# Four attention blocks on one core: in head slots with up to three tiles the values come before the chunk, and shifts come behind the values

### Which function is being tuned?

```python
def head_block(x, ...):                      # layers 0 and 1 (layer 1 adds xn, not x, and has biases)
    xn = group_norm(x)                       # 16 or 32 groups, mean and variance over tokens and group
    q, k, v = split(xn @ w_qkv)              # per head 16 channels
    p = softmax(q @ k.T / 4)                 # 1024 x 1024 for each of 8 heads of 8 images
    return (p @ v) @ w_out + b_out + x
def full_block(x, ...):                      # layer 2 (layer norm) and layer 3 (group norm)
    h = norm(x)
    p = softmax((h @ wq + bq) @ (h @ wk + bk).T / sqrt(128))
    return x + (p @ (h @ wv + bv)) @ wp + bp
```

### Which lines change?

In the patterns for slots with a chunk and up to three tiles, V comes before C. At V, shifts are issued behind the values and not in front of them, in every slot that moves its shifts to V. A second pass marks what follows values directly, or follows something marked, as `by_columns`; before, only what precedes values was marked. The norm's last step (`apply`) is on GpSimd before and after.

```diff
-    CHUNK_PATTERNS = {0: "PPCV", 1: "TPPCV", 2: "TPTPCV", 3: "TPTPTCV", 4: "TPTCUTPTV"}
+    CHUNK_PATTERNS = {0: "PPVC", 1: "TPPVC", 2: "TPTPVC", 3: "TPTPTVC", 4: "TPTCUTPTV"}
...
                 elif step == "V":
-                    order += shifts
-                    order += ([("values", n - 1, 0, 2)] if len(values) == 2 else values) + ends
+                    order += ([("values", n - 1, 0, 2)] if len(values) == 2 else values) + shifts + ends
...
             if (c[0] == "shift" or c[0] == "chunk" and c[1] in COLUMNS) and (
                     follows[0] == "values" or follows in self.by_columns):
                 self.by_columns.add(c)
+        for c, after in zip(on_tensor, on_tensor[1:]):
+            if (after[0] == "shift" or after[0] == "chunk" and after[1] in COLUMNS) and (
+                    c[0] == "values" or c in self.by_columns):
+                self.by_columns.add(after)
```

### Where does the old version spend its time?

One profiled execution on the slowest core, in us unless ns is written; L12 is line 12 of the kernel. 1 busy time (PEld: TensorE's weight loads), 2 busy tenths in 40 slices (PEclk: granted clock), 3 DMA queues, 4 the chain that ended last, 5 costly groups with the idle time before them and its releaser, 6 DMA issues.

```text
span 2281.7 us, 41605 instructions
## 1 busy us (share of the span) xinstructions
PE 2145.4 (94%) x16748; PEld 1152.1 (50%) x16748; DVE 1687.5 (74%) x3104; ACT 1445.8 (63%) x1698; POOL 408.4 (18%) x541
## 2 busy tenths in 40 slices
PE   5999999999999999999999999999999998999999
PEld 3444343444633367333763347533475334745888
DVE  6899898889688866787668876788767866772433
ACT  1577676776477754777458774577646875477554
POOL 3102201220121311112120221203111030021131
PEclk7899999999999999999999999999999999999999
DMA  5404133140312213040230402204040050000000
GB/s 136 87 9 92 41 67 73 32 93 3 68 37 60 35 29 74 11 82 13 52 61 2 94 2 60 54 2 94 2 87 17 2 88 7 6 6 1 5 6 19
DMA packets 48590, 97.45 MB, mean 43 GB/s; under 512 B 7824, under 2 KB 10640, under 8 KB 48272
## 3 DMA queue, kind: packets, MB, share of 16 engines
q1 hardware_dynamic: 48400, 94.81, 20.0%
HBM read 55.98 MB, written 37.75 MB: 41 GB/s over the span
## 4 chain that ended last, share of the span: by engine, by line
PE 73%; DVE 19%; issue 4%; ACT 2%; POOL 1%; DMA 1%; SPq 0%; POOLq 0%; ACTq 0%; DVEq 0%
PE outs L1339 17%; PE work L1285 16%; DVE part_max L1077 14%; PE outs L1379 10%; PE pairs L1357 8%; PE pairs L1313 6%; PE pairs L1201 5%; PE work L1210 5%; PE pairs L1210 3%; PE work L1207 1%; DVE o_turn L1089 1%; DVE stats L1015 1%; ACT probs L966 1%; DVE neg_max L1109 1%; DVE oT L1104 1%
## 5 line engine op out<-in xcount | busy, mean ns | idle before, releaser
L1077 DVE TENSOR_REDUCE part_max<-work 128x1 f32<-128x512 f32 x2048 | 1283.2, 681 | 228.2 <-PE work L1285 223.1
L966 ACT ACTIVATE probs<-pairs 128x1024 f32<-128x1024 f32 x1024 | 1004.8, 1022 | 375.3 <-PE pairs L1313 362.9
L1285 PE MATMUL work<-k_stack,q_stack 62*128 62x512 f32 x2048 | 726.4, 461 | 31.9 <-DVE part_max L1077 26.1
L1313 PE MATMUL pairs<-q_stack,k_stack 64*128 64x512 f32 x2048 | 604.0, 438 | 11.1 <-DMA q_stack<-shift_parts 9.4
L1285 PEld LDWEIGHTS work<-k_stack,q_stack 62*128 62x128 f32 x2048 | 316.5, 187 | 552.8 <-DVE part_max L1077 407.9
L1339 PE MATMUL outs<-probs,v_heads 128*32 128x256 f32 (+1 forms) x5448 | 588.6, 497 | 6.8 <-DVE o_turn L1089 6.7
L1109 DVE TENSOR_REDUCE neg_max<-pairs 128x1 f32<-128x1024 f32 x128 | 156.6, 1224 | 254.7 <-PE pairs L1357 254.6
L1313 PEld LDWEIGHTS pairs<-q_stack,k_stack 64*128 64x128 f32 x2048 | 273.6, 186 | 61.1 <-ACT probs L966 38.6
L973 ACT ACTIVATE probs<-pairs,neg_max 128x1024 f32<-128x1024 f32 x128 | 142.6, 1114 | 244.8 <-DVE neg_max L1109 244.8
L1379 PE MATMUL outs<-v_full,probs 128*128 128x128 f32 x2048 | 258.4, 279 | 4.8 <-issue 4.8
L1379 PEld LDWEIGHTS outs<-v_full,probs 128*128 128x128 f32 x2048 | 241.3, 192 | 37.4 <-issue 34.2
(11 more groups left out here) (126 smaller groups left out, 1121.2 us busy)
## 6 DMA issues: line engine op xcount, KB each, us to landing
k_scratch<-parts SPq DMA_DIRECT2D x64, 256.0 KB
q_scratch<-parts SPq DMA_DIRECT2D x64, 256.0 KB
k_stack<-k_scratch SPq DMA_DIRECT2D x64, 256.0 KB, 6.9
q_stack<-q_scratch SPq DMA_DIRECT2D x64, 256.0 KB, 9.8
k_stack<-k_scratch SPq DMA_DIRECT2D x64, 128.0 KB, 8.5
q_stack<-q_scratch SPq DMA_DIRECT2D x64, 128.0 KB, 10.7
q_stack<-shift_parts SPq DMA_DIRECT2D x256, 4.0 KB
tmp<-x SPq DMA_DIRECT2D x7, 512.0 KB, 3.5
```

Source lines behind the costliest of these rows:

```text
L966: nc.scalar.activation(probs[:, plan.prob[u], 2 * n:2 * n + 2, :], pairs[:, plan.half["pair", t], :, :], ACT.Exp, scale=HEAD_SCALE).then_i ...
L1077: nc.vector.tensor_reduce(part_max[:, r % 2, column:column + 1], bank_of(("tile", r, n)), AX_X, ALU.max, negate=True).then_inc(tile_max, 1)
L1285: nc.tensor.matmul(bank_of(("tile", r, n)), qs[rows, i, a, heads, P * t:P * (t + 1)], ks[rows, i, keys, heads, :], start=True, stop=True). ...
L1313: last = nc.tensor.matmul(pairs[:, plan.half["pair", t], half, :], ks[rows, i, key // QT, first + n, P * (key % QT):P * (key % QT + 1)], q ...
```

### How fast was the old version?

| what | before |
|---|---|
| median of 3 runs | 2286.01 us |
| the profiled execution's own time / its span | 2283.49 us / 2281.7 us |
| PE busy (share of the span) | 2145.4 us (94%) |
| DVE busy | 1687.5 us (74%) |
| ACT busy | 1445.8 us (63%) |
| POOL busy | 408.4 us (18%) |
| chain that ended last | PE 73%, DVE 19%, issue 4%, ACT 2% |
| 1000 to 1200 us, busy | PE 190.78, DVE 144.40, ACT 120.63 us |
| 2000 to 2290 us, busy | PE 268.94, DVE 118.00, ACT 171.84 us |

### What did the forecast say?

The prediction took TensorE to bound the kernel where the change acts. Of 19.0 us of idle time, 10 to 12 us would stay saved after the return; 2286 - 12 + 2 = 2276 us, range 2264 to 2290.

### Faster or slower?

Change in run time: -0.4%.

The changed kernel takes 2275.24 us (median of 5 runs, 2273.18 to 2279.84), the kernel before 2285.48 us (5 runs, 2283.77 to 2286.83). The ratio is 0.996, with a 95% interval of 0.9947 to 0.9974: 10.2 us less. The profiled execution took 2274.18 us, its span 2272.4 us.

What follows compares the result with a forecast made beforehand.

Steps and rivals of the forecast that it cites:

- The idle time that can go: TensorE's idle time before four groups of chunk products and shifts: 19.0 us, nearly all of it expected to go.
- The products keep their own time: Chunk products stay in 32-column pieces, the mark being carried forward from the values too, so their own time stays.
- The return, a third to half of the gain: Before later tiles, a third to half of 19.0 us comes back, VectorE having no less to do; 10 to 12 left.
- A late shift costs 2 us: Shifts end a values step later and VectorE waits for ScalarE's copy, 25.6 us before, mostly hidden; 2 us charged.
- The sum: Whole kernel: 2286 us, less 12 gained, plus 2 charged for late shifts, makes 2276 us.
- The way to a slower kernel that I had named: Next slots' tiles reduced late by VectorE; 64 shifts, some 100 chunks lose 0.15 us each: 2294 us; slower had chance 0.18.

### Why the prediction held on the time and missed on the return

- **The main cause.** The kernel became 10.2 us faster (2285.48 to 2275.24 us), mostly because the values, which have all they need, now run while VectorE catches up with the tiles whose PSUM banks the next product needs (that of a chunk, which is a step of a norm or projection, or that of a shift). The kernel goes by slots; each has two *pairs* of scores for ScalarE, the values of the slot before, and some tiles. The 123 compared slots with a moved chunk got 20.8 us shorter, 18.8 of it in the 56 slots of three tiles that do not stand behind another such slot. With VectorE's maxima cut to half their columns in both kernels, slots of this kind gained 7.6 us, and the whole kernel was 9.1 us slower in the new order (2184.62 to 2193.71 us). The new order by itself saved nothing in the ten slots with fewer than three tiles (0.0 us). In four slots, 2.7 of the 18.8 us, the moved product had waited for ScalarE's exponential and not for VectorE. The Trainium skill (TensorE: Matmul & The Clock Gate, Part 2, Step-by-step: what each phase is for) says that matmuls stay in program order and only weight loads are pulled ahead. The traces agree: in one slot the exponentials that the values read had ended at 1017.45 us, and the values started at 1019.19, behind the product that stood in front of them, 1.06 us after the last tile; in the new order it was 0.33 us.
- **The idle time that can go** was put at 19.0 us before the four groups of chunk products and shifts, nearly all of it: right, 0.6 us is left.
- **The products keep their own time:** right. The forms and counts are the same (472 pieces at 63.6 us before, 64.2 us after).
- **The return, a third to half of the gain: the share was low and its reason wrong.** I had said it would come back before later tiles because VectorE has no less to do, 7 to 9 us. It did come back before later tiles, but 13.4 us in the 45 slots without a chunk behind a slot with a moved one. With VectorE's maxima cut from 681 to 416 ns, 44 of them still lost 10.5 us. What these 44 wait for is, for the most part, the chunk's own place in PSUM: the values used to stand between the product and the next tiles, and gave ScalarE or VectorE 1 us to take it out. With the third tile moved behind the second pair, the slots behind a v product went from 2.44 back to 2.20 us (2.13 before the change), while the same edit in the kernel before changed nothing (2286.01 against 2287.07 us, ratio 0.9995, 0.9982 to 1.0009). The Trainium skill (Perfetto Trace Analysis, Optimizing Tensor Performance, Matmuls) advises rotating independent matmul groups through different PSUM banks so that taking one out overlaps the next. These kernels rotate through three, and the traces show how far that overlap reaches: in the new order the third tile behind a product, which has the product's bank, came 0.60 us after the second and not 0.24, when VectorE had taken the product.
- **More of the return is hidden among the gains.** 57 slots with a moved chunk stand behind another one and pay the same wait: a tile there waits for ScalarE to take out the k or q product of the slot in front, 15.8 us in 45 waits, none before the change. With full maxima they still came out 2.0 us shorter; with half of each maximum left out they were 7.4 us longer than in the old order (3.19 against 3.06 us each).
- **The return is not all one wait.** Moving the third tile gave back 3.6 of 13.4 us only, and the kernel's time did not change measurably (2275.47 us). Behind image copies, which lie in a half of `pairs`, the second pair waits for ScalarE's copy (2.60 us per slot against 2.13). Behind the first product of a norm the slots grew from 2.12 to 2.55 us, partly because the second tile is late by VectorE's queue: with half of each maximum left out they took 2.37 against 2.13, so about 0.24 of 0.42 us stays when VectorE is fast.
- **A late shift costs 2 us: wrong in sign, and small.** VectorE's waits for ScalarE's first part of the shift fell from 25.6 to 17.4 us, with 2.8 us new for the product itself. With the shifts moved alone the kernel took 2284.77 us against 2287.07 (ratio 0.9998, 0.9985 to 1.0012). In the traces shifts gain 3.2 us in slots of their own, and 17 slots with chunk and shift gain 5.2 us with both moves, 1.9 with the chunks alone and 1.3 with the shifts alone.
- **The sum** came out at the forecast 10 us by luck, because two errors met: more was gained (20.8 + 3.2 us, not 19.0) and more came back (13.4 us, not 7 to 9 and 2). The way to a slower kernel that I had named, late tiles in the next slots, is real; at 13.4 us it is less than the gain in front of it. Its price did not come out of its own terms: 64 shifts and 100 chunks at 0.15 us are 25 us, which is 2311 us and not 2294, and either lies outside the range up to 2290 us that stood beside a chance of 0.18 for slower.

### What carries over to other kernels?

Where a ready instruction stands behind one that needs a buffer, swap them, but count what then stands between that buffer's filling and its next use: here 20.8 us were saved in the slots with the swap and 13.4 us paid in those behind them. Compare two traces slot by slot before believing the idle column, since it fell by 18 us before the moved steps for a gain of 10. A group's sum near zero can be a gain and a loss: split the slots by what stands in front of them. And the worth of such an order depends on which engine is late: with half of VectorE's work on the maxima left out the same swap costs 9.1 us.

### What did the runs show of the hardware?

- **Waits hide in TensorE's busy time.** With half of each maximum left out, PE's recorded waits for `part_max` fell by about 26 us (46.7 to 20.7), but the span fell by 97.0 us (2281.7 to 2184.7), and PE's busy time by 49.3 us (2145.4 to 2096.1), with the same matmuls. After the change itself PE was busy 9.4 us longer in a span 9.3 us shorter. The Trainium skill (Perfetto Trace Analysis, its opening note) calls matmul busy time a bad metric for how close a kernel is to roofline, because matmuls are pipelined. These traces agree that it says little: the same matmuls made TensorE busy for 2145.4 us in one and 2096.1 us in the other.
- **The granted clock goes with much of the spread.** In 35 runs of the kernel before on one chip the mean granted clock lay between 0.979 and 0.987; the run at 0.979 took 2297.1 us, two of the three fastest had 0.987 and took 2280.48 and 2280.49 us; a straight line through all 35 gives 1.8 us per 0.001. The stretches at the low level (1.2 GHz) fall in different slots from run to run, so two single traces are better compared without the slots that they touch: for the chunks moved alone that turns a profiled span 1.4 us longer than before (2283.1 us, clock 0.981) into 4.6 us less, and 6.2 us less without one more slot just in front of such a stretch; the timed ratio gives 5.9.
